# Gate product of the first chunk moved to the second iteration, six weight pieces under way, fourth ternary piece placed later

## The edit

- The first chunk's gate product, its weight casts (`project(3)`), its copy and its store move from the first iteration to the second. There it comes after the V product and ahead of the transposes of x.
- Each weight piece n from 6 on is issued only when piece n - 6 has landed.
- The fourth FFN piece of an iteration (`weights(c, 3)`) moves on ScalarE behind the gate copy, and on VectorE behind the product of scores and decays and the q norms. In the last two iterations the third piece moves too.
- Wa is laid out on the host as 128 x 128; five large memsets move behind the first chunk's normalization, and ScalarE and GpSimd wait for fewer of them.

```diff
# load_p (SyncE)
+            if n >= 6:
+                e.wait_ge(d_stg[(n - 6) % 16], 16 * ((n - 6) // 16 + 1))
...
+            if c == 1:
+                store_g(0)
...
-                e.wait_ge(s_gb, c + 1)
-                e.dma_start(out=sG[c * C:(c + 1) * C, :], in_=GO[:]).then_inc(d_sg, 16)
+                if c:
+                    store_g(c)
# pool
-        e.dma_start(out=WST[0][:, 0:128].rearrange("p (k h) -> p k h", h=H),
-                    in_=dWa.rearrange("(k p) h -> p k h", p=128)).then_inc(d_wa, 16)
+        e.dma_start(out=WST[0][:, 0:128], in_=dWa).then_inc(d_wa, 16)
...
-        e.wait_ge(s_init, 16)
+        e.wait_ge(s_init, 12)
# pe
-                if c:
+                if c >= 2:
                     e.wait_ge(s_gb, c)
                 turned(PA, WK, c, s_k)
...
                 plain(PB, WV, c, s_v, (s_kz, a + 1) if a >= 0 else None)
+            if c == 1:
+                for p in range(2):
+                    e.wait_ge(s_cast[p], 16)
+                e.wait_ge(s_e, 1)
+                plain(PA, WG, 0, s_g)
             if c + 1 < NCH:
                 e.wait_ge(s_xn, c + 2)
-                if a >= 0:
+                if c == 1:
+                    e.wait_ge(s_gb, 1)
+                elif a >= 0:
                     e.wait_ge(s_e, 2 * a + 1)
...
-                if c == 0:
-                    for p in range(2):
-                        e.wait_ge(s_cast[p], 16)
-                    e.wait_ge(s_kt, 1)
-                else:
+                if c:
                     e.wait_ge(s_e, 2 * a + 1)
-                plain(PA, WG, c, s_g, (s_xnt, c + 2) if c + 1 < NCH else None)
+                    plain(PA, WG, c, s_g, (s_xnt, c + 2) if c + 1 < NCH else None)
# dve
-        for t, v in ((BLKF, 0.0), (SELB, 0.0), (KZ, 0.0), (QZ, 0.0), (RD, 0.0), (M, 0.0), (MSB, 0.0), (STG, 0.0),
...
+        for t, v in ((BLKF, 0.0), (SELB, 0.0), (STG, 0.0), (ONES, 1.0), (C1E5, 1e-5), (C1E6, 1e-6),
...
         front2(0)
+        e.memset(RD[:], 0.0).then_inc(s_init, 1)
         rows(0)
+        for t in (KZ, QZ, M, MSB):
+            e.memset(t[:], 0.0).then_inc(s_init, 1)
...
                 e.tensor_copy(out=KZ4, in_=PBT.rearrange("p (f j d) -> p f j d", f=8, j=2)).then_inc(s_kz, 1)
+            if c == 1:
+                project(3)
...
                 project(2)
-                project(3)
                 rows(1)
...
             if c == NCH:
                 rows(NCH)
-            else:
+            elif c < NCH - 1:
                 weights(c, 2)
-                weights(c, 3)
...
                                 scalar2=1e-6, op0=OP.max, op1=OP.mult).then_inc(s_qn, 1)
+            if c >= NCH - 1:
+                weights(c, 2)
+            weights(c, 3)
# act
+            if c == 1:
+                project(3)
+            if c != NCH:
+                weights(c, 2)
             if c < NCH:
                 e.wait_ge(s_v, c + 1)
...
                 e.copy(out=VB[p][:], in_=PB[:]).then_inc(s_vb, 1)
+            if c == 1:
+                e.wait_ge(s_g, 1)
+                e.copy(out=GO[:], in_=PA[:]).then_inc(s_gb, 1)
...
+            if c == NCH:
+                weights(c, 2)
+            if 1 <= c < NCH:
+                e.wait_ge(s_g, c + 1)
...
+                e.copy(out=GO[:], in_=PA[:]).then_inc(s_gb, 1)
             weights(c, 3)
...
-            if c == 0:
-                project(3)
-            if c < NCH:
-                e.wait_ge(s_g, c + 1)
...
-                e.copy(out=GO[:], in_=PA[:]).then_inc(s_gb, 1)
```

More of the change, by code:

```diff
@@ L46, in build_program @@
     dWo = nc.dram_tensor("Wo", [E, E], F32, kind="ExternalInput").ap()
-    dWa = nc.dram_tensor("Wa", [E, H], F32, kind="ExternalInput").ap()
+    dWa = nc.dram_tensor("Wa", [128, 128], F32, kind="ExternalInput").ap()
     dAlog = nc.dram_tensor("A_log", [1, H], F32, kind="ExternalInput").ap()
@@ L353, in load_xq, with store_g @@
                             in_=blocks(sXQ, c, 256, q)).then_inc(d_xr, 16)
+        def store_g(c):
+            e.wait_ge(s_gb, c + 1)
+            e.dma_start(out=sG[c * C:(c + 1) * C, :], in_=GO[:]).then_inc(d_sg, 16)
         load_x(0)
@@ L867, in rows @@
             e.tensor_copy(out=XNT[j % 2][:].rearrange("p k t -> p (k t)"), in_=PAT).then_inc(s_xnt, 1)
-        for t, v in ((BLKF, 0.0), (SELB, 0.0), (KZ, 0.0), (QZ, 0.0), (RD, 0.0), (M, 0.0), (MSB, 0.0), (STG, 0.0),
-                     (ONES, 1.0), (C1E5, 1e-5), (C1E6, 1e-6), (C1E8, 1e-8), (CL10, LN2_10)):
+        for t, v in ((BLKF, 0.0), (SELB, 0.0), (STG, 0.0), (ONES, 1.0), (C1E5, 1e-5), (C1E6, 1e-6),
+                     (C1E8, 1e-8), (CL10, LN2_10)):
             e.memset(t[:], v).then_inc(s_init, 1)
-        e.wait_ge(s_init, 13)
+        e.wait_ge(s_init, 8)
         e.memset(STG[:, 48:64], 1.0).then_inc(s_init, 1)
@@ L898, in dve @@
         e.wait_ge(d_const, NCONST)
+        e.wait_ge(s_init, 16)
         e.tensor_copy(out=RD[0:48, :, :],
@@ L1085, in dve @@
                                  EX[:, hf * 1024:(hf + 1) * 1024]).then_inc(s_p, 1)
-            if c == NCH:
-                weights(c, 2)
-                weights(c, 3)
             if c < NCH:
@@ L1280, in act @@
         z = {k: v[:] for k, v in SZ.items()}
-        e.wait_ge(s_init, 16)
+        e.wait_ge(s_init, 11)
         def front_a(c):
@@ L1429, in act @@
                 e.activation(out=EW[p][:], in_=z["wcc"], func=AF.Exp, bias=CL10[:]).then_inc(s_ew, 1)
+            if c == NCH:
+                weights(c, 2)
+            if 1 <= c < NCH:
+                e.wait_ge(s_g, c + 1)
+                if o >= 0:
+                    e.wait_ge(d_satt, 16 * (o + 1))
+                else:
+                    e.wait_ge(d_sg, 16 * c)
+                e.copy(out=GO[:], in_=PA[:]).then_inc(s_gb, 1)
             weights(c, 3)
@@ L1558 @@
         "Wq": f32(L0_attn_Wq), "Wk": f32(L0_attn_Wk), "Wv": f32(L0_attn_Wv),
-        "Wg": f32(L0_attn_Wg), "Wo": f32(order(np.asarray(L0_attn_Wo), 8, 1)), "Wa": f32(L0_attn_Wa),
+        "Wg": f32(L0_attn_Wg), "Wo": f32(order(np.asarray(L0_attn_Wo), 8, 1)), "Wa": f32(np.asarray(L0_attn_Wa).reshape(8, 128, H).transpose(1, 0, 2).reshape(128, 128)),
         "A_log": f32(L0_attn_A_log).reshape(1, H),
```

## The computation

```python
xn = _layernorm(x)                                   # x: (8, 4096, 1024)
q, k = _l2norm(heads(xn @ Wq)), _l2norm(heads(xn @ Wk))
v = heads(xn @ Wv)                                   # 16 heads of 64
alpha = jnp.exp(-jnp.exp(A_log) * softplus(xn @ Wa + dt_bias))
cum_log = jnp.cumsum(jnp.log(alpha + 1e-08), axis=1)
l_mat = jnp.where(causal, jnp.exp(cum_log[..., :, None] - cum_log[..., None, :]), 0.0)
out = (q @ k.T * l_mat) @ v                          # per head
out = out * jax.lax.rsqrt(jnp.mean(out * out, -1) + 1e-06) * rms_w
attn = out * _silu(xn @ Wg) @ Wo
# the FFN: weights rounded to -1, 0, 1 over their mean size, activations to 8 bits by row
ffn = bitlinear(_gelu(bitlinear(xn, w1, b1)), w2, b2)
return x + attn + ffn
```

## Baseline

| what | value |
|---|---|
| median / lowest of 3 runs | 1754.46 / 1752.87 us |
| the profiled execution: time, span | 1752.6 us, 1751.0 us |
| TensorE busy | 1651.5 us (94%) |
| VectorE, ScalarE, GpSimd busy | 1310.2, 1113.0, 589.1 us |
| chain that ended last | TensorE 81%, DMA 6%, VectorE 4%, ScalarE 3% |
| granted TensorE clock, mean per core | 0.981 to 0.985 |

### Its profile

How to read it: one execution, slowest core, us unless ns; L and a number is a source line. 1 busy time by engine, 2 the same in 40 slices (tenths; PEclk the granted TensorE clock), 3 DMA queues, 4 the chain that set the end, 5 groups by cost and what they waited for, 6 DMA issues and landing times.

```text
span 1751.0 us, 40808 instructions; the slowest of 8 cores (1740.7 to 1751.0 us)
## 1 busy us (share of the span) xinstructions
PE 1651.5 (94%) x13108; PEld 951.1 (54%) x13108; DVE 1310.2 (75%) x2234; ACT 1113.0 (64%) x1589; POOL 589.1 (34%) x316
## 2 busy tenths in 40 slices
PE   2699999999999999679999999999999999999998
PEld 2477777777777767334444444444444444444443
DVE  5476679997677898667778677786777867778674
ACT  2456666666666666576667666676666766667663
POOL 4255555555555555232121221212212122121220
PEclk9899999999999999889999999999999999999999
DMA  9687666666676666454334243443434433333322
GB/s 297 212 245 212 176 166 180 166 162 176 169 187 163 170 167 167 143 153 126 103 106 127 94 121 103 116 120 92 119 103 118 118 95 117 103 118 118 103 85 66
DMA packets 176066, 248.68 MB, mean 142 GB/s; under 512 B 65904, under 2 KB 119056, under 8 KB 175728
## 3 DMA queue, kind: packets, MB, share of 16 engines
q1 hardware_dynamic: 175344, 245.73, 49.5%
q0 software_dynamic: 512, 0.35, 0.2%
HBM read 172.61 MB, written 64.88 MB: 136 GB/s over the span
## 4 chain that ended last, share of the span: by engine, by line
PE 81%; DMA 6%; DVE 4%; issue 3%; ACT 3%; SPq 2%; DVEq 0%; ACTq 0%; POOL 0%; POOLq 0%
PE PY L799 24%; PE PH L634 23%; PE PYW L828 6%; PE PC L580 5%; PE PA L590 5%; PE PB L590 5%; PE PA L580 5%; SPq L336 1%; DMA W2Q<-Wq 1%; DVE PX L1084 1%; DMA scr_att<-GO 1%; DMA W2Q<-Wg 1%; DMA WST<-w2t 1%; PE PB L667 1%; PE PB L670 1%
## 5 line engine op out<-in xcount | busy, mean ns | idle before, releaser
L634 PE MATMUL PH<-W1Q,XNT 128*128 128x512 fp8e4 x2048 | 449.9, 380 | 14.3 <-DVE HG L1112 13.6
L799 PE MATMUL PY<-W2Q,HQF 128*128 128x512 fp8e4 x2032 | 451.7, 381 | 3.8 <-DVE HQF L1136 3.8
L634 PEld LDWEIGHTS PH<-W1Q,XNT 128*128 128x128 bf16 x2048 | 200.7, 98 | 258.0 <-issue 18.7
L799 PEld LDWEIGHTS PY<-W2Q,HQF 128*128 128x128 bf16 x2032 | 199.4, 98 | 245.9 <-issue 8.1
L561 POOL TENSOR_TENSOR ATN<-ATBB,RR 128x1024 bf16<-128x1024 bf16 x32 | 60.8, 1900 | 545.8 <-DVE RR L1198 545.8
L1112 DVE SCALAR_TENSOR_TENSOR HG<-PH,A1ALL,B1BC 128x1024 f32<-128x1024 f32 x128 | 163.6, 1278 | 8.8 <-PE PH L634 7.3
L1467 ACT ACTIVATE HQI<-HG,QS 128x1024 int8<-128x1024 f32 x128 | 136.5, 1137 | 45.5 <-DVE QS L1207 45.5
L1119 DVE TENSOR_REDUCE HMX<-HG 128x1 f32<-128x1024 f32 x128 | 155.1, 1212 | 0.0
L1458 ACT ACTIVATE DUMPB<-HG 128x1024 bf16<-128x1024 f32 x128 | 135.3, 1057 | 25.9 <-ACT HG L1452 24.8
L573 POOL TENSOR_TENSOR XB<-X,B2BC 128x1024 f32<-128x1024 f32 x32 | 75.4, 2356 | 214.6 <-DVE YOUT L1226 214.6
L1452 ACT ACTIVATE HG<-HG 128x1024 f32<-128x1024 f32 x128 | 134.8, 1053 | 20.0 <-DVE HG L1112 19.5
(11 more groups left out here) (189 smaller groups left out, 2703.2 us busy)
## 6 DMA issues: line engine op xcount, KB each, us to landing
X<-x SPq DMA_DIRECT2D x64, 512.0 KB, 5.6
WST<-w1t SPq DMA_DIRECT2D x64, 512.0 KB, 4.0
WST<-w2t SPq DMA_DIRECT2D x64, 512.0 KB, 4.3
scr_hq<-HQI SPq DMA_DIRECT2D x128, 128.0 KB, 1.9
HQS<-scr_hq SPq DMA_DIRECT2D x128, 128.0 KB, 3.2
y<-YOUT SPq DMA_DIRECT2D x31, 512.0 KB, 2.7
scr_g<-GO SPq DMA_DIRECT2D x32, 256.0 KB, 4.0
QZ<-QT SPq DMA_DIRECT2D x64, 128.0 KB, 6.2
```

The costliest lines, as they stand in the source:

```text
L634: m = e.matmul(PH[pr % 2][:, ns * 512:(ns + 1) * 512], XNT[c % 2][:, kt, :], W1Q[:, lo:lo + 512], start=(kt == 0), stop=(kt == 7))
L799: m = e.matmul(PY[:, ns * 512:(ns + 1) * 512], HQF[:, kt, :], W2Q[:, kt * E + ns * 512: kt * E + (ns + 1) * 512], start=(kt == 0), stop=(k ...
```

## A guess before measuring

Weight arrival was taken to bound the kernel up to about 74 us, then TensorE. Start 8, steady stage 5 and turn 1 us off 1754.5 gave 1740.5 us, range 1729 to 1750 us.

## On the chip

The kernel needs nearly the same time, 0.42% more.

The changed kernel takes 1761.95 us in the median (1760.04 the lowest) against 1754.46 us (1752.87 the lowest). The ratio is 1.0042, 95% interval 1.0022 to 1.0062: slower by 0.4%, about 7.5 us, where 14 us of gain had been forecast and 1750 us was the upper end of the range. Medians further down include some disturbed executions; the ratios leave them out and are the numbers to compare. The profiled execution took 1762.51 us, its span is 1761.0 us. What does differ is the chain of work that ended last: TensorE has 73% of it where it had 81%, VectorE 8% where it had 4%.

The account below looks back on a forecast made before the run.

Parts of the forecast that it names:

- the work stays, so I count about half, 5 us: Steady stage: moving the fourth ternary piece frees gate copy and norms, waits of 5.2 and 4.2 us; about half gained.
- Start, 19 us earlier: First to second iteration: without the gate product ahead, the second chunk's K product starts near 55 us instead of 73.73.
- Second iteration, 10.6 us given back: Second iteration: gate product and copy cost 4.6 us; casts in the decay chain and late x cost 6 us more.
- Net gain of 8 us at the start: Start and second iteration together: 19 - 4.6 - 6, about 8 us gained.
- The prediction's own way to end on the other side: Second and third iteration: transfers collide, engines wait behind late gate casts, start loses 8 us, leaving about 1757 us.
- Turn to the second stage, 1 us: Passage from the first to the second stage: a gain of 1 us.
- Second stage nothing: Second stage: no gain from the change.

## Looking back

### Why the prediction was wrong

**The main cause of the slowdown is the place of VectorE's fourth clip, behind the q norms (Q2E) and ahead of the next chunk's statistics.** There it runs against GpSimd's RD product of 3.6 us, waits for that to end and takes 1.55 us in the median; with GpSimd idle the clip takes 0.68 us. And there nothing hides it: it stands in the chain Q2E, the clip, the statistics of x, z, the logarithm of alpha, the attention copy, the transpose of K and the V product. Over six ternary iterations (chunks 11 to 16 on all cores, medians, us after the begin of the K product) Q2E comes 0.6 us earlier (3.79 to 3.18), because the copy to LT ahead of it no longer waits for the clip. But the statistics behind it come 1.0 us later (3.87 to 4.85), the attention copy 1.0 us later (7.73 to 8.71) and the V product 0.5 us later (10.86 to 11.32). Taken round VectorE's loop (means of the same iterations), the way from the statistics to the next Q2E got 1.0 us shorter (20.4 to 19.4 us), and the way from Q2E to the statistics 1.7 us longer (0.1 to 1.8 us); the iteration went from 20.5 to 21.2 us.

Four other kernels show it. The iterations with clips between chunks 9 and 18 and between 25 and 31 took 8.2 us more together in the changed kernel. With both engines' pieces put back they were level with before, and the kernel's ratio was 0.9982. With only the pieces moved it was 1.0044. With ScalarE's order put back and VectorE's clip left, the loss between chunks 9 and 18 stayed (190.4 us against 184.6), and so did both ways round the loop (19.5 and 1.8 us). With the clip cut to 64 columns it still took 1.05 us, the iteration came to 20.8 us, and 2.0 of the 6.2 us remained. How much of the loss a clip of 0.68 us without any wait would leave at this place wasn't measured. By the loop it would be none: 19.4 + 0.7 us is less than the 20.5 us of before, an estimate from these figures.

**The step that failed: "the work stays, so I count about half, 5 us" of gain in the steady stage.** The waits it counted, for the gate copy (5.2 us) and for the norms (4.2 us), did go, to 1.0 us and to none. But the work didn't stay the same: the 64 clips went from 84.7 to 91.4 us, as those of an iteration now meet RD in addition to the GpSimd products that they met before. And the sum left out what stands behind the new place. What TensorE no longer waits for the norms it waits further down that chain: 12.3 us for the attention copy and 4.8 us for the transposed x. The rows before could have told it: the third and fourth clip took 3.29 us for two, 1.9 us more than 2 x 0.68, while GpSimd's VP product ran. So the 5 us forecast as a gain became a loss of 8 us. The Trainium skill ("SBUF — State Buffer", section "Who interferes with whom") says that VectorE's tensor_scalar can use a port pair shared with GpSimd, and that whoever issues first holds it for the whole instruction while the other blocks fully. The traces agree: the clip ends 0.55 us after RD 112 times of 112, and 0.05 us after it with a sixteenth of the columns. The same section says that a VectorE instruction with two SBUF inputs contends with a GpSimd one that reads SBUF; the 16-column combination of 2.03 us, met when RD was held back behind the clip, agrees. That kernel took 1775.1 us.

**Start, 19 us earlier: it was 13.9 us.** The K product of chunk 1 began at 59.83 in place of 73.73 us. The prediction let K, Q and V weights land by 46 us and put this K product at 55. The last V piece landed at 51.3 us, against 52.8 us before, and the V product began at 52.59 us after 54.07. The weight pieces landed in the order of their issue before as well, so the limit of six could win little there. 46 us was too early because more than the counted 13.6 MB goes ahead: 291 GB/s up to 51.3 us are 14.9 MB, among them gate pieces under way, and the rate of the first slice fell from 297 to 283 GB/s. The rest of the way to the K product took 8.5 us, where the prediction had 9. The limit was not tried by itself.

**Second iteration, 10.6 us given back: it was 13.4 us**, from the K product of chunk 1 to that of chunk 2 (31.7 us against 18.3). The gate product took 3.6 us, waited 1.3 us for its casts and 1.2 us for its copy, as foreseen. The rest is mainly the wait for x of the third chunk and for the first FFN piece behind the gate weights (6.7 us of VectorE, 8.7 us of ScalarE), which holds up the K copy, 3.2 us of TensorE, and a V product of 5.5 us in place of 3.6. The granted clock during that V product is 0.65 on average, a mix of its two levels of 1.2 and 2.4 GHz, after TensorE had idled for 3.2 and 0.8 us; it was 1.00 in the same place before. With those loads issued ahead of the gate weights the K copy of chunk 1 came 5.6 us sooner and that of chunk 4 2.6 us; the kernel's ratio was 1.0021 against 1.0042, with intervals that overlap.

**Net gain of 8 us at the start: not there.** At the K product of chunk 2 0.5 us was left in the profiled cores (91.49 against 91.99), and FFN pieces that came late in the iterations after it took that and 2 us more: ScalarE waited 8.1 us for them there, against 4.9 us before. The prediction's own way to end on the other side was of this kind: transfers that collide in the second and third iteration, the start 8 us slower, 1757 us. The traces show such waits, but they cost far less than that. Timed alone, the gate part with the six pieces under way and the memsets made the kernel 3 us faster (ratio 0.9982), where 8 us had been forecast; its trace shows no such gain (the K copy of chunk 4 at 143.8 us against 142.1), and the timed ratio decides. So the start didn't cause the slowdown.

**Turn to the second stage, 1 us:** 0.8 us (29.0 to 28.2 us between the first bias additions of chunks 0 and 1), in the first chunk of that stage, but the cores scatter by about 2 us there (28.7 to 30.4 before, 27.6 to 30.0 after). Second stage nothing: right.

What stays open is how 3 us of timed gain of the gate part divide between the gate product, the limit of six pieces and the memsets; the traces of single executions scatter by as much.

### What to carry to other kernels

Before an instruction is moved on VectorE, look at what GpSimd runs at the new place, and compare the instruction's time with GpSimd idle and busy: a fixed distance between the two engines' ends is the sign of a wait inside the busy time. A wait that is taken off one consumer is a gain only if the new place isn't ahead of another that stands on the chain; follow the chain from the new place to the next product. Loads that stand behind put-off work in a full transfer queue hold the next iteration up, so try to issue those first; here it won 5.6 us at the second chunk, though the timed runs don't secure a gain at the end.

### What the runs showed of the hardware

- A clip from int8 to fp8 of 1024 columns takes 0.68 us with GpSimd idle. Begun under a GpSimd product it ends 0.55 us after that product's end, up to 2.96 us long in the profiled core; with 64 columns, 0.05 us after. The profile counts all of it as busy time.
- The wait hits tiny instructions as well: 16 columns with two SBUF inputs took 2.03 us in place of 0.18 us under the 3.6 us product. The kernel before has one in nearly every iteration: the copy of 16 columns out of CC into WC takes 1.53 us in the median under GpSimd's square of Q (SQ) and ends 0.03 us after it, 232 times on the eight cores, against 0.18 us the 24 times without it. That is some 1.3 us of waiting on VectorE in an iteration of either kernel; whether an iteration gets shorter without it was not tried.
- The wait goes both ways. VP takes 1.90 us by itself, and 2.33 us when a clip is already running at its begin; then it ends 1.75 to 1.76 us after the clip, 120 times before and 110 times after.
- Not every VectorE instruction waits. In the kernel before, RD ran from 321.55 to 325.15 us, and under it the products of PSUM and EX (1.21 us each) and the statistics of x (0.68 us) took no longer than elsewhere.
